# One attention-and-experts layer on one core: the order of the first loads, 16 more turns ahead of the experts, and half of the output projection moved into the last unit of attention

## The chip, the cores and the metric

The kernel runs on one core of a Trainium2 chip. A core has TensorE (matrix products and transposes, here called turns, written to PSUM, eight banks of 512 float32 in each of 128 partitions), VectorE, ScalarE, GpSimd, and SyncE, which issues the DMAs. The engines run their own instruction streams and wait for each other through semaphores. In the profile they are PE (with PEld for its weight loads), DVE, ACT, POOL and SP. The metric is the device time of one execution in microseconds (us), the median of several runs.

## The reference

One layer with two halves, on x of 2 × 2048 tokens with 256 features, all in float32:

```python
q, k, v = x @ WQ.T + bQ, x @ WK.T + bK, x @ WV.T + bV          # 16 heads of 16 features
scores  = q k / sqrt(16) + rel_bias(query - key), causal        # bias from a table, clipped at distance 511
x       = layernorm(x + softmax(scores) v @ WO.T + bO)
logits  = x @ Wr.T                                              # 4096 tokens, 48 experts
vals, idx = top_k(logits.T, 128)                                # each expert picks its 128 tokens
w       = softmax(vals)
y       = gelu(x[idx] @ W1[e, s] + b1) @ W2[e, s] + b2          # 4 slices s, of 64 outputs each
out     = layernorm(x + scatter_add(idx, y * w))
```

## The kernel before

*Start and tiles.* SyncE issues all weights and small vectors, then two tiles of x (`load_x`), 512 tokens each. TensorE waits until ten of these loads are in (`loaded_w`), turns WQ, WK, WV, WO, Wr, b1, b2 and the table, and VectorE copies each out of PSUM; it then makes the shifted bias rows (`wide`, `wide_h`), which SyncE stores and loads again as `bq`, a 2 MB table by query (`load_bias_q`). Eight tiles follow. In each, TensorE turns x, projects queries and keys (`queries_keys`, four parts) and values (`project_values`, two parts); ScalarE, VectorE and GpSimd split each part into three bfloat16 pieces, SyncE stores them (`store_split`, 6 issues for queries, 6 for keys; `store_values`), and from tile 1 on loads chunks of them in the layout of attention (`load_chunk`). A part's buffer is written again only when its store of the tile before has landed. From tile 3 (`LEAD_TILE`) the row maxima of attention's first unit are made between the projections; they are the first that read `bq`.

*Attention.* Eight units (a batch and four heads each) of 40 steps; a step is one block of 128 keys against one tile of 512 queries: score products, bias products, exponentials on ScalarE, and the product with the values of the step before. The row maxima of the next unit run beside it on TensorE and VectorE; the last unit has none beside it in its last 20 steps. Where a tile of queries ends, its output is turned, scaled and stored (`store_att`).

*Norm stage.* Eight passes (`PAIRS`), each with 128 rows of the first and second half of both batches; a batch's part of a pass is called a half. SyncE loads attended rows and x (`load_tokens`, two issues per half), TensorE turns the attended rows (`attended`), ScalarE copies, TensorE projects with WO (`project_out`), VectorE adds x and bO (summed on GpSimd), takes mean and variance, ScalarE takes the root, VectorE scales to x1, TensorE turns x1 (`turn_x1`) and makes the logits (`route`). TensorE works one pass ahead:

```python
for i in range(1, PAIRS - 1):
    project_out(i)
    turn_x1(i - 1)
    attended(i + 1)
    route(i - 1)
```

Passes 0 to 3 need only the query tiles 0 and 2 of each batch, passes 4 to 7 the tiles 1 and 3.

*Search and experts.* VectorE searches each expert's largest logits, sorts and merges them; TensorE has three short groups of turns in this stage (`turn_lists`, `turn_pairs`, `turn_sorted`) and then waits for the first gathered tokens. Each expert is a turn of its tokens, 32 records of the first product (`hidden`, L1675), the gelu on ScalarE, the second product, a turn and a scatter. In a float32 matmul the profile counts two records for one instruction; a turn is one.

Of the kernel before, what the change touches and what calls it, by code (L numbers as in the profile page):

```python
# [15 lines left out]
F32 = mybir.dt.float32  # L16
# [7 lines left out]
P = 128  # L24
# [9 lines left out]
EPS = 1e-5  # L34
# [30 lines left out]
PIECES = [(5 * e + 1) // 2 for e in range(19)] + [SEARCH]  # L65
LEAD_TILE = 3
# [89 lines left out]
def moe_layer(nc, x, WQ, bQ, WK, bK, WV, bV, WO, bO, table, Wr, W1, b1, W2, b2, out):  # L156
    ctx = ExitStack()
    with ctx:
# [6 lines left out]
        def dram(name, shape, dt):  # L165
# [39 lines left out]
            loaded_w loaded_b1 loaded_b2 zeroed consts bqk_scaled v_cleared turned turned_copied bias_step bias_stored  # L205
# [14 lines left out]
        loaded_w, zeroed, consts = s["loaded_w"], s["zeroed"], s["consts"]  # L220
# [71 lines left out]
        at_in = sc("at_in", [P, 2, 2, D], F32)  # L292
        xr = sc("xr", [P, 2, 2, D], F32)
        xb = sc("xb", [P, 2, 2, D], F32)
        atT = sc("atT", [P, 2, DT, PAIR], F32)
        res = sc("res", [P, 2, 2, D], F32)
        x1 = sc("x1", [P, 2, 2, D], F32)
        x1T = sc("x1T", [P, 2, DT, PAIR], F32)
        stats = sc("stats", [P, 4, 6], F32)
        mv = sc("mv", [P, 4, 2], F32)  # L300
        var = sc("var", [P, 4], F32)
        std = sc("std", [P, 4], F32)
        rstd = sc("rstd", [P, 4], F32)
# [29 lines left out]
        nothing = sc("nothing", [P, FT * D], F32)  # L333
        xg = sc("xg", [P, NBUF, D], F32)
# [30 lines left out]
        def _(sp):  # L365

            for n, w in enumerate((WQ, WK, WV, WO)):
                sp.dma_start(w_nat[:, n, :, :], w.rearrange("(t p) i -> p t i", p=P)).then_inc(loaded_w, 16)
            sp.dma_start(wr_nat[:, :], Wr).then_inc(loaded_w, 16)
            sp.dma_start(tab_nat[:, :, :],  # L370
                         table[MAXLEN - 1:2 * MAXLEN - 1, :].rearrange("(r p) h -> p r h", p=P)).then_inc(loaded_w, 16)
# [3 lines left out]
            with nc.allow_non_contiguous_dma(reason="two small bias vectors, one element to a partition"):  # L375
                for n, b in enumerate((bQ, bK)):
                    sp.dma_start(bqk[:, 2 * n:2 * n + 2], b.rearrange("(t p) -> p t", p=P)).then_inc(loaded_w, 16)
            for dst, b in ((bV_b, bV), (bO_b, bO)):
                sp.dma_start(dst[:, :], b.rearrange("(a n) -> a n", a=1).to_broadcast([P, D])).then_inc(loaded_w, 16)

# [4 lines left out]

            load_x(0, 0)
            load_x(1, 1)

            sp.wait_ge(s["bias_step"], 8)
            sp.dma_start(bias_dram[:, :, :], wide_h[:, :, :]).then_inc(s["bias_stored"], 16)  # L390
            sp.dma_start(biasw_dram[:, :], wide[:, :]).then_inc(s["bias_stored"], 16)
# [25 lines left out]

            sp.wait_ge(s["bias_stored"], 32)
            load_bias_q(0, 0)
# [82 lines left out]
            for n in range(2 * 4):  # L502
# [36 lines left out]
            store_att(7, 3, 1, 3)  # L539


            for u in range(2):
                sp.wait_ge(att_stored[u], 16 * 16)
# [19 lines left out]
            for u in range(2):  # L563
                load_tokens(0, u)
# [1184 lines left out]
```

## Time and profile before

| | |
|---|---|
| median of 3 runs | 1555.26 us (1554.69 to 1557.81) |
| the profiled execution's own time | 1560.67 us |
| its span, first to last instruction | 1558.3 us |
| mean granted TensorE clock in it | 0.953 |
| PE busy | 1363.0 us (87%) |
| DVE busy | 1106.8 us (71%) |
| ACT busy | 743.0 us (48%) |
| POOL busy | 243.9 us (16%) |

Up to 150 us the tiles are projected, from there to 1094 attention runs, then comes the norm stage to 1161, the search to 1242, the experts, and the last norm up to 1558. The rows shown further down come from several views: one lists instructions in order of time with the idle time of their engine before them and what ended it; one follows the chain of waits back from the last instruction; one gives busy times in chosen stretches. The clock column (PEclk) is the granted share of full speed: 1.00 is 2.4 GHz, 0.50 is 1.2 GHz.

### The profile page before, as it was taken

How to read it: one execution, taken by the hardware profiler on the slowest of the kernel's cores; microseconds unless marked ns; L12 is line 12 of the kernel's file. 1: busy time of each engine (PE TensorE's matmuls, PEld its weight loads, DVE VectorE, ACT ScalarE, POOL GpSimd, SP SyncE). 2: the span in 40 equal slices, each digit the busy share in tenths (PEclk: the TensorE clock that was granted, in tenths of full speed). 3: DMA queues.
4: the chain of work that ended last, by engine and by line, in shares of the span. 5: the costliest groups of instructions: out<-in, count | busy, mean ns of one | idle time of the engine just before them, and what ended most of it. 6: DMA issues, size and time to landing. Idle time of an engine off the chain costs nothing.

```text
span 1558.3 us, 31279 instructions
## 1 busy us (share of the span) xinstructions
PE 1363.0 (87%) x12240; PEld 663.4 (43%) x12240; DVE 1106.8 (71%) x3414; ACT 743.0 (48%) x1207; POOL 243.9 (16%) x296
## 2 busy tenths in 40 slices
PE   6898999999999999999999999999770099999980
PEld 4554333333333323333333333322660099999970
DVE  4478777777777777787778877860479878863336
ACT  2433555555555556466456456457330034444434
POOL 3322100000000000000000000000320134445434
PEclk9999999999999999999999999999885599999995
DMA  5876523122143112212212200000569268988858
GB/s 167 249 245 226 160 80 73 38 75 67 57 152 73 56 59 67 66 59 66 66 59 61 72 5 6 9 4 5 179 229 369 76 183 239 251 236 240 249 141 323
DMA packets 157043, 196.35 MB, mean 126 GB/s; under 512 B 29408, under 2 KB 117376, under 8 KB 155808
## 3 DMA queue, kind: packets, MB, share of 16 engines
q1 hardware_dynamic: 147680, 181.76, 37.9%
q0 software_dynamic: 9216, 12.59, 4.0%
q8 instruction: 97, 1.59, 0.4%
q14 instruction: 50, 0.41, 0.1%
HBM read 149.75 MB, written 48.75 MB: 127 GB/s over the span
## 4 chain that ended last, share of the span: by engine, by line
PE 74%; DVE 12%; ACT 6%; DMA 3%; issue 2%; SPq 1%; POOL 1%; ACTq 0%; DVEq 0%; POOLq 0%
PE banks L1471 15%; PE banks L1460 14%; PE banks L1418 14%; PE banks L1675 12%; PE banks L1432 5%; ACT probs L775 5%; PE banks L1690 3%; DVE dump L957 3%; PE banks L1392 2%; PE banks L1579 2%; DVE mpart L961 2%; DVE top_i L1102 1%; DVE top_v L1100 1%; DVE logits L1104 1%; PE banks L1483 1%
## 5 line engine op out<-in xcount | busy, mean ns | idle before, releaser
L775 ACT ACTIVATE probs<-banks 128x1024 f32<-128x1024 f32 (+3 forms) x640 | 538.2, 893 | 413.4 <-PE banks L1432 319.2
L957 DVE CUSTOM_DVE_ANT_0 dump<-banks,bq 128x512 f32<-128x512 f32 (+3 forms) x896 | 520.6, 630 | 144.3 <-PE banks L1460 142.3
L1460 PE MATMUL banks<-K,Q 96*128 96x512 bf16 (+3 forms) x1280 | 435.6, 351 | 17.8 <-DVE mpart L957 5.9
L1418 PE MATMUL banks<-Q,K 99*128 99x512 bf16 (+3 forms) x1280 | 402.2, 349 | 14.6 <-ACT probs L775 11.5
L1471 PE MATMUL banks<-probs,Vs 128*32 128x512 f32 (+3 forms) x2560 | 300.0, 541 | 0.2 <-ACT probs L775 0.2
L1460 PEld LDWEIGHTS banks<-K,Q 96*128 96x128 bf16 x1280 | 123.8, 97 | 320.0 <-DVE mpart L957 149.8
L961 DVE TENSOR_REDUCE mpart<-banks 128x1 f32<-128x512 f32 (+3 forms) x384 | 189.4, 551 | 53.3 <-PE banks L1460 52.8
L1675 PE MATMUL banks<-xgT,w 128*128 128x128 f32 x1536 | 195.9, 287 | 1.2 <-DVE xgT L1263 1.2
L1418 PEld LDWEIGHTS banks<-Q,K 99*128 99x128 bf16 x1280 | 121.4, 98 | 176.4 <-ACT probs L775 106.6
L1675 PEld LDWEIGHTS banks<-xgT,w 128*128 128x128 f32 x1536 | 186.8, 198 | 9.6 <-issue 9.6
L837 ACT ACTIVATE hid<-banks,b_c 128x128 f32<-128x128 f32 x384 | 109.4, 368 | 152.0 <-PE banks L1675 152.0
L633 POOL CAST m_parts<-negm 128x16 bf16<-128x16 f32 x32 | 6.3, 196 | 865.2 <-DVE negm L967 865.2
L1432 PE MATMUL banks<-bk,flip 64*32 64x512 f16 (+3 forms) x3584 | 104.2, 301 | 0.0
L1471 PEld LDWEIGHTS banks<-probs,Vs 128*32 128x32 f32 x2560 | 50.4, 108 | 92.3 <-issue 86.2
L1263 DVE COPY xgT<-banks 128x256 f32<-128x256 f32 x48 | 20.3, 423 | 87.9 <-PE banks L1663 87.9
L957 DVE DVE_READ_ACCUMULATOR2_ANT mpart<- 128x1 f32 x896 | 74.3, 83 | 0.0
L1392 PE MATMUL banks<-xT,WT 128*128 128x512 f32 x128 | 64.6, 636 | 0.9 <-ACT xT L740 0.7
L1432 PEld LDWEIGHTS banks<-bk,flip 64*32 64x32 f16 x3584 | 31.0, 88 | 67.2 <-issue 64.4
L1625 PE MATMUL banks<-ident,top_v 128*128 128x128 f32 x2 | 0.7, 374 | 63.1 <-DVE rev L1117 63.1
L745 ACT ACTIVATE parts<-banks,bqk_s 128x512 bf16<-128x512 f32 x32 | 22.0, 687 | 65.0 <-PE banks L1392 37.7
L1690 PE MATMUL banks<-hid,w 128*64 128x128 f32 x768 | 52.5, 279 | 0.0
L647 POOL TENSOR_TENSOR parts<-rest,parts 128x512 bf16<-128x512 f32 x32 | 36.7, 1158 | 94.6 <-ACT parts L750 94.6
(165 smaller groups left out, 1087.2 us busy)
## 6 DMA issues: line engine op xcount, KB each, us to landing
w<-L_ffn_W SPq DMA_DIRECT2D x48, 1024.0 KB, 6.0
bq<-bias_wide SPq DMA_DIRECT2D x8, 2048.0 KB, 8.5
w<-L_ffn_W SPq DMA_DIRECT2D x48, 256.0 KB, 9.4
v_groups<-v_st SPq DMA_DIRECT2D x8, 1024.0 KB, 7.7
Vs<-v_groups SPq DMA_DIRECT2D x8, 1024.0 KB, 4.9
q_split<-parts SPq DMA_DIRECT2D x48, 128.0 KB
k_split<-parts SPq DMA_DIRECT2D x48, 128.0 KB
Q<-q_split SPq DMA_DIRECT2D x32, 192.0 KB, 3.0
```

Source lines behind the costliest of these rows:

```text
L647: nc.gpsimd.tensor_tensor(parts[:, j, 2], rest[:, j % 2], parts[:, j, 1], ALU.subtract).then_inc(s["s3_done"], 1)
L775: nc.scalar.activation(probs[:, kt % 2, half, :, q0:QB], ps[:, 2 * half:2 * half + 2, q0:QB], ACT.Exp).then_inc(s["exp_done"], 1)
L837: nc.scalar.activation(hid[:, n % 2, j, :], ps[:, 2 + 2 * (n % 2) + j // 4, (j % 4) * P:(j % 4 + 1) * P], ACT.Gelu, bias=b1_c[:, n, j:j + ...
L957: V.tensor_tensor_reduce(out=dump[:, place, 0:width], in0=bank[:, 0:width], in1=bq_of[p][:, h, col:col + width][:, ::-1], scale=1.0, scala ...
L961: V.reduce_max(dst, bank[:, 0:width], AX.X).then_inc(s["max_done"], 1)
L1392: last = mm(ps[:, 2 + j % 2, :], lhsT=WT[:, j // 2, it, (j % 2) * P:(j % 2 + 1) * P], rhs=xT[:, n % 2, it, :], start=it == 0, stop=it == D ...
L1418: last = mm(ps[:, h, q0:QB], lhsT=Ks[p][0:ROWS + MROWS, h, kt * P:(kt + 1) * P], rhs=Qs[p][0:ROWS + MROWS, h, qb * QB + q0:(qb + 1) * QB], ...
L1432: last = mm(ps[k0:k0 + 32, h, q0:q0 + band], lhsT=flip[64 * (h % 2):64 * (h % 2) + 64, :], rhs=bk_of[p][64 * (h % 2):64 * (h % 2) + 64, h ...
L1460: mm(ring_bank(g, (t, h))[:, 0:(hi - lo) * P], lhsT=Qs[p][0:ROWS, h, i * P:(i + 1) * P], rhs=Ks[p][0:ROWS, h, lo * P:hi * P], start=True, ...
L1471: last = mm(ps[32 * h:32 * h + 32, 6, q0:QB], lhsT=Vs_of[p][:, kt, h, :], rhs=probs[:, kt % 2, h // 2, h % 2, q0:QB], start=kt == 0, stop= ...
L1675: last = mm(ps[:, 2 + 2 * (n % 2) + m // 4, (m % 4) * P:(m % 4 + 1) * P], lhsT=w1_of[w][:, sl, it, :].rearrange("p (c j) -> p c j", j=2)[: ...
L1690: last = mm(ps[64 * side:64 * side + 64, 1, h * P:(h + 1) * P], lhsT=w2_of[w][:, sl, j * KO:(j + 1) * KO], rhs=hid[:, n % 2, 2 * sl + j, : ...
```

## The change

Three things are changed.

1. *The start.* Every load has a semaphore of its own and stands in the order of use: WQ, the first tile of x, WK, bQ and bK, WV, the table, bV, the second tile of x, then WO, Wr, b1, b2, bO. TensorE turns WQ, x, WK, WV and the table, each behind its own load, and goes on with the first tile. The making of the bias rows on VectorE (`bias_wide`) stands in tile 0 behind the first values; the turns of WO, Wr, b1 and b2 (`turn_later_weights`, `keep_later_weights`) stand at the end of tile 0. SyncE stores the bias rows in tile 0 between the stores of queries and keys, and issues the load of `bq` behind the keys' store, ahead of the values' store.
2. *The last unit.* The turns of attended rows and the output projections of passes 0 to 3 (`EARLY` = 4, eight halves) stand in the steps 28 to 36 of unit 7, one half a step (`early_pe`, `early_dve`): a half is turned in one step and projected in the next, in the three banks that the row maxima used. VectorE makes the copy, the sum, the mean and the variance there. SyncE loads these halves during the unit. Behind attention one root serves the four passes, VectorE scales them one after the other (`scale_rows`; x1 has four buffers, x1T two), TensorE turns and routes them, and passes 4 to 7 follow as before; the load of pass 4 waits for the last unit's last store.
3. *Ahead of the experts.* TensorE makes 16 turns of the identity into a bank that nobody reads, behind `turn_sorted(0)`.

```diff
+EARLY, EARLY_STEP = 4, 28
...
+        x1 = sc("x1", [P, EARLY, 2, 2, D], F32)
+        x1T = sc("x1T", [P, 2, 2, DT, PAIR], F32)
...
+            load_w(0, WQ, s["loaded_wq"])
+            load_x(0, 0)
+            load_w(1, WK, s["loaded_wk"])
+            with nc.allow_non_contiguous_dma(reason="two small bias vectors, one element to a partition"):
+                for n, b in enumerate((bQ, bK)):
+                    sp.dma_start(bqk[:, 2 * n:2 * n + 2], b.rearrange("(t p) -> p t", p=P)
+                                 ).then_inc(s["loaded_bqk"], 16)
+            load_w(2, WV, s["loaded_wv"])
             sp.dma_start(tab_nat[:, :, :],
...
+            load_x(1, 1)
+            load_w(3, WO, s["loaded_wo"])
+            sp.dma_start(wr_nat[:, :], Wr).then_inc(s["loaded_wr"], 16)
...
+            def store_bias():
+                sp.wait_ge(s["bias_step"], 8)
+                sp.dma_start(biasw_dram[:, :], wide[:, :]).then_inc(s["bias_stored"], 16)
+                sp.dma_start(bias_dram[:, :, :], wide_h[:, :, :]).then_inc(s["bias_stored"], 16)
...
                 store_split(n, 0)
                 store_split(n, 1)
+                if n == 0:
+                    store_bias()
                 store_split(n, 2)
                 if n in (4, 6):
                     store_rows(0, (n - 4) // 2)
                 store_split(n, 3)
+                if n == 0:
+                    sp.wait_ge(s["bias_stored"], 32)
+                    load_bias_q(0, 0)
                 store_values(n)
...
+            sp.wait_ge(att_stored[0], 16 * 16)
             for u in range(2):
                 load_tokens(0, u)
-            next_tokens(1)
-            for i in range(0, PAIRS - 2):
+            for i in range(1, EARLY):
+                next_tokens(i)
+            store_att(7, 3, 1, 3)
+            for u in range(2):
+                store_x1(0, u)
+            sp.wait_ge(att_stored[1], 16 * 16)
+            next_tokens(EARLY)
+            for i in range(1, EARLY):
+                for u in range(2):
+                    store_x1(i, u)
+            next_tokens(EARLY + 1)
+            for i in range(EARLY, PAIRS - 2):
                 next_tokens(i + 2)
...
+            act.wait_ge(s["var_done"], 1)
+            nc.scalar.activation(std[:, :, :], var[:, :, :], ACT.Sqrt).then_inc(s["std_done"], 1)
+            turn_x1(0)
+            for i in range(1, EARLY):
+                turn_x1(i)
+                keep_logits(i - 1)
+            keep_logits(EARLY - 1)
+            turn_attended(EARLY)
+            turn_attended(EARLY + 1)
...
+            def early_dve(k):
+                if k < 2 * EARLY:
+                    dve.wait_ge(s["at_turned"], k + 1)
+                    V.tensor_copy(atT[:, k % 2].rearrange("p t c -> p (t c)"), ps[:, RING[k % 2], :]
+                                  ).then_inc(s["at_copied"], 1)
+                if k > 0:
+                    sum_half((k - 1) // 2, (k - 1) % 2, ps[:, RING[2], :])
+                    mean_half((k - 1) // 2, (k - 1) % 2)
...
                 keep_values(n, 0)
+                if n == 0:
+                    bias_wide()
...
                 keep_values(n, 1)
+                if n == 0:
+                    keep_later_weights()
...
+            def scale_rows(i):
+                j = i % EARLY
+                for u in range(2):
+                    if i >= EARLY:
+                        dve.wait_ge(x1_stored[u], 16 * (i - EARLY + 1))
+                        dve.wait_ge(s["x1_turned"], 2 * (i - EARLY) + u + 1)
+                    for v in range(2):
+                        last = V.tensor_scalar(x1[:, j, u, v], res[:, j, u, v], mv[:, j, 2 * u + v, 0:1],
+                                               rstd[:, j, 2 * u + v:2 * u + v + 1], ALU.subtract, ALU.mult)
+                    last.then_inc(s["x1_done"], 1)
...
+            def turn_later_weights():
+                pe.wait_ge(s["loaded_wo"], 16)
+                pe.wait_ge(turned_copied, 3)
+                turn_w(3, 4)
+                pe.wait_ge(s["loaded_wr"], 16)
+                pe.wait_ge(s["bias_step"], 1)
...
+            def turn_attended(i, u, bank):
+                pe.wait_ge(at_loaded[u], 16 * i + 16)
+                for it in range(DT):
+                    for v in range(2):
+                        last = tp(bank[:, it * PAIR + v * P:it * PAIR + (v + 1) * P],
+                                  at_in[:, u, v, it * P:(it + 1) * P], ident[:, :])
+                last.then_inc(s["at_turned"], 1)
+
+            def project_half(i, u, bank):
+                pe.wait_ge(s["at_copied"], 2 * i + u + 1)
+                for v in range(2):
+                    for it in range(DT):
+                        last = mm(bank[:, v * D:(v + 1) * D], lhsT=atT[:, u, it, v * P:(v + 1) * P],
+                                  rhs=WOT[:, it, :], start=it == 0, stop=it == DT - 1)
+                last.then_inc(s["y_ready"], 1)
+
+            def early_pe(k):
+
+                if k < 2 * EARLY:
+                    if k == 0:
+                        pe.wait_ge(s["att_done"], NQB * GROUPS - 1)
+                        pe.wait_ge(s["m_copied"], NQB * GROUPS)
+                    wait(pe, s["at_copied"], k - 1)
+                    turn_attended(k // 2, k % 2, ps[:, RING[k % 2], :])
+                if k > 0:
+                    wait(pe, s["res_done"], k - 1)
+                    project_half((k - 1) // 2, (k - 1) % 2, ps[:, RING[2], :])
 
...
+            pe.wait_ge(s["loaded_wq"], 16)
+            turn_w(0, 4)
             turn_x(0)
+            pe.wait_ge(s["loaded_wk"], 16)
+            turn_w(1, 5)
+            pe.wait_ge(s["loaded_wv"], 16)
+            turn_w(2, 6)
+            turn_table()
+            pe.wait_ge(turned_copied, 3)
             for n in range(8):
+                if n == LEAD_TILE:
+                    pe.wait_ge(turned_copied, 7)
...
-            pe.wait_ge(s["att_done"], NQB * GROUPS - 1)
+            pe.wait_ge(s["res_done"], 2 * EARLY)
...
-            attended(0)
-            project_out(0)
-            attended(1)
-            for i in range(1, PAIRS - 1):
+            turn_x1(0)
+            for i in range(1, EARLY):
+                turn_x1(i)
+                route(i - 1)
+            route(EARLY - 1)
+            attended(EARLY)
+            project_out(EARLY)
+            attended(EARLY + 1)
...
             turn_sorted(0, ps[:, 2, :])
+            for n in range(16):
+                tp(ps[:, 3, (n % 4) * P:(n % 4 + 1) * P], ident[:, :], ident[:, :])
             pe.wait_ge(s["top_read"], 3)
```

## Rows read from the trace of the kernel before

**Rows 1.** The chain that ended last, by engine (page, whole span)

```profile
PE 74%; DVE 12%; ACT 6%; DMA 3%; issue 2%; SPq 1%; POOL 1%; ACTq 0%; DVEq 0%; POOLq 0%
```

**Rows 2.** The start in order of time: start us, us, engine, line, operation [idle]

```profile
0.72 0.46 SPq L368 DMA_DIRECT2D w_nat<-L_attn_WQ  x1
...
6.73 0.98 SPq L383 DMA_DIRECT2D x_sb<-L_attn_x  x2
...
11.16 3.64 PE L1356 MATMUL banks<-ident,w_nat 128*128 128x128 f32 x16 [11.16 <-DMA bO_b<-L_attn_bO]
...
17.40 0.68 DVE L893 COPY tabT<-banks 16x512 f32<-16x512 f32 x1 [0.23 <-PE banks L1372]
...
20.80 6.65 PE L1392 MATMUL banks<-xT,WT 128*128 128x512 f32 x8 [0.67 <-ACT xT L740]
...
21.71 0.11 DVE L907 MEMSET wide_h<- 16x64 uint32 x1
```

**Rows 3.** Stretches: length, busy time by engine, PEclk, DMA share, GB/s

```profile
26.00:34.00 8.00, 8.00 (x31) 5.00 (x30) 2.50 (x5) 4.05 (x7) 2.29 (x2) 1.00 0.94 322
...
46.00:51.00 5.00, 5.00 (x17) 2.88 (x17) 0.94 (x3) 0.62 (x1) 2.25 (x2) 1.00 0.56 185
```

**Rows 4.** Tiles 0 to 2 in order of time, columns as before

```profile
24.34 0.38 SPq L415 DMA_DIRECT2D bq<-bias_wide  x1
...
39.66 0.47 SPq L433 DMA_DIRECT2D v_groups<-v_st  x1
...
41.14 7.07 SPq L427 DMA_DIRECT2D q_split<-parts  x6
...
51.09 0.69 ACT L745 ACTIVATE parts<-banks,bqk_s 128x512 bf16<-128x512 f32 x1 [4.25 <-DMA q_split<-parts]
```

**Rows 5.** One step of the last unit in order of time (TensorE)

```profile
1064.24 1.04 PE L1418 MATMUL banks<-Q,K 99*128 99x512 bf16 x4
...
1065.21 1.07 PE L1471 MATMUL banks<-probs,Vs 128*32 128x512 f32 x8
```

**Rows 6.** A stretch of the last unit, columns as in rows 3

```profile
1066.20:1086.80 20.60, 19.09 (x180) 3.77 (x176) 0.00 (x0) 15.24 (x17) 0.00 (x0) 1.00 0.01 2
```

**Rows 7.** Attention's end, norm stage's start, in order of time

```profile
1093.25 0.43 PE L1471 MATMUL banks<-probs,Vs 128*32 128x128 f32 x8 [0.16 <-ACT probs L775]
...
1095.61 0.42 DVE L989 TENSOR_TENSOR att<-banks,recip 128x256 f32<-128x256 f32 x1
...
1100.99 1.08 PE L1569 MATMUL banks<-ident,at_in 128*128 128x128 f32 x4 [5.77 <-DMA at_in<-attended]
...
1104.36 5.81 PE L1579 MATMUL banks<-WOT,atT 128*128 128x256 f32 x16
...
1113.48 1.38 DVE L1078 TENSOR_SCALAR x<-res,mv,rstd 128x256 f32<-128x256 f32 x4
```

**Rows 8.** Chain of waits, norm stage to search: start us, us, what

```profile
1124.29 3.65 PE banks L1579 x16
...
1127.94 0.87 PE banks L1588 x8
...
1129.68 1.01 PE banks L1600 x32
...
1153.61 0.69 DVE res L1058
...
1161.33 1.24 DVE top_v L1100
```

**Rows 9.** Landing of the norm stage's loads of attended rows

```profile
DMA to landing us min/median/max: 2.5/3.3/5.1
```

**Rows 10.** The first two experts in order of time (TensorE)

```profile
1245.84 0.68 PE L1663 MATMUL banks<-ident,xg 128*128 128x128 f32 x2 [5.91 <-DMA xg<-normed,idx_c]
...
1247.12 6.25 PE L1675 MATMUL banks<-xgT,w 128*128 128x128 f32 x32 [0.61 <-DVE xgT L1263]
...
1254.21 4.01 PE L1675 MATMUL banks<-xgT,w 128*128 128x128 f32 x32 [0.61 <-DVE xgT L1263]
```

More of the change, by code:

```diff
@@ L374, in _ @@
             sp.dma_start(b2_nat[:, :], b2.rearrange("e s k -> e (s k)")).then_inc(s["loaded_b2"], 16)
[L375 to L379, printed above, removed]
-            def load_x(n, u):
-                sp.dma_start(x_sb[:, u], x.rearrange("b t d -> (b t) d")[bass.ds(n * QB, QB), :].rearrange(
-                    "(a p) d -> p a d", p=P)).then_inc(x_loaded[u], 16)
[L386 to L391, printed above, removed]
+            sp.dma_start(bO_b[:, :], bO.rearrange("(a n) -> a n", a=1).to_broadcast([P, D])
+                         ).then_inc(s["loaded_bo"], 16)
+            def store_bias():
+                sp.wait_ge(s["bias_step"], 8)
+                sp.dma_start(biasw_dram[:, :], wide[:, :]).then_inc(s["bias_stored"], 16)
+                sp.dma_start(bias_dram[:, :, :], wide_h[:, :, :]).then_inc(s["bias_stored"], 16)
             def load_chunk(hg, p, c):
@@ L1069, in norm1 @@
-                dve.wait_ge(s["std_done"], i + 1)
-                V.reciprocal(rstd[:, :], std[:, :]).then_inc(s["ln_rstd"], 1)
-                dve.wait_ge(s["ln_rstd"], i + 1)
-                for u in range(2):
-                    if not (isinstance(i, int) and i == 0):
-                        dve.wait_ge(x1_stored[u], 16 * i)
-                        dve.wait_ge(s["x1_turned"], 2 * i + u - 1)
-                    for v in range(2):
-                        last = V.tensor_scalar(x1[:, u, v], res[:, u, v], mv[:, 2 * u + v, 0:1],
-                                               rstd[:, 2 * u + v:2 * u + v + 1], ALU.subtract, ALU.mult)
-                    last.then_inc(s["x1_done"], 1)
@@ L1084, in _ @@
+            V.reciprocal(rstd[:, :, :], std[:, :, :]).then_inc(s["ln_rstd"], 1)
+            dve.wait_ge(s["ln_rstd"], 1)
+            for i in range(EARLY):
+                scale_rows(i)
+            for i in range(EARLY, PAIRS):
                 norm1(i)
@@ L1373, in _, with turn_table @@
-            last.then_inc(turned, 1)
-            pe.wait_ge(turned_copied, 7)
-            pe.wait_ge(s["bias_step"], 1)
+            def turn_table():
+                pe.wait_ge(s["loaded_table"], 16)
+                for r in range(4):
+                    last = tp(ps[0:H, 7, r * P:(r + 1) * P], tab_nat[:, r, :], ident[:, :])
+                last.then_inc(turned, 1)
+            def turn_later_weights():
[5 more added lines that the diff above has]
+                for it in range(DT):
+                    last = tp(ps[:, 7, it * E:(it + 1) * E], wr_nat[:, it * P:(it + 1) * P], ident[0:E, 0:E])
+                last.then_inc(turned, 1)
+                pe.wait_ge(s["loaded_b1"], 16)
+                for j in range(2):
+                    for r in range(2):
+                        tp(ps[:, 5, (2 * j + r) * 96:(2 * j + r + 1) * 96], b1_nat[:, r, j::2], ident[0:96, 0:96])
+                pe.wait_ge(s["loaded_b2"], 16)
+                for h in range(2):
+                    last = tp(ps[:, 5, 4 * 96 + h * E:4 * 96 + (h + 1) * E], b2_nat[:, h * P:(h + 1) * P],
+                              ident[0:E, 0:E])
+                last.then_inc(turned, 1)
@@ L1605, in _ @@
             pe.wait_ge(s["att_done"], 32)
[L1607 to L1610 removed]
+            turn_x1(0)
[6 more added lines that the diff above has]
+            attended(EARLY + 1)
+            for i in range(EARLY + 1, PAIRS - 1):
                 project_out(i)
```

226 lines of the change are left out of this document (114 added, 112 removed).

## The prediction

> **What bounds the kernel now.** I read the chain of waits on the page first, then the start in order of time, then the stretch from the last unit of attention to the experts. The chain is TensorE's for 74% of the span [rows 1]. So a microsecond of TensorE time put into a stretch where TensorE sets the pace costs a microsecond, and an idle stretch of TensorE is where something can be won. Three such stretches lie where the change works.
>
> *The start.* Fourteen loads are issued from 0.72 to 7.71 us, x last; TensorE's first instruction waits for the last bias vector and begins at 11.16; the first projection of queries begins at 20.80 [rows 2]. Its 8 records take 6.65 us, 0.83 each, and the 16 turns of the weights 3.64, 0.23 each [rows 2]; the turns of one pass of the norm stage take 0.87 for 8, 0.11 each [rows 8]. So TensorE runs at the lower level (1.2 GHz) in all of the start, whatever level the clock column shows there. From 26 to 34 us the DMA engines are full (322 GB/s) [rows 3]: that is the 2 MB bias table `bq`, issued at 24.34 [rows 4], which nobody waits for before tile 3.
>
> *Tiles 1 to 4.* Here the transfers set the pace. ScalarE is ready for tile 2, but waits 4.25 us until 51.09 for the store of tile 1's queries; SyncE's six issues of that store take 7.07 us from 41.14, behind the store of the values at 39.66 [rows 4].
>
> *The seam behind attention.* The last product with the values begins at 1093.25 and ends at 1093.68; the attended rows are scaled at 1095.61; TensorE then sits idle for 5.77 us until the stored rows are back at 1100.99, and its clock has fallen by then: the first 16 records of the output projection take 5.81 us, later ones 3.65 [rows 7, 8]. From there on TensorE is saturated: a pass is 3.65 projection, 0.87 turn of x1, 0.87 turn of the attended rows, 1.01 logits, 6.40 in all [rows 8]. The search for the largest logits begins at 1161.33 [rows 8], 67.65 us behind the end of attention.
>
> *Ahead of the experts.* TensorE waits 5.91 us for the first gathered tokens; their turn takes 0.68 us, and the first expert's 32 records 6.25 us, where the second's take 4.01 [rows 10].
>
> **The change part by part.** The sum is made against the profiled execution's own time, 1560.67 us (span 1558.3); the median of the runs is 1555.26, 5.4 lower, and the difference is carried over to it.
>
> *Front, gained.* WQ is issued at 0.72 and x's first half right behind it, so x should be in by about 5 us (a landing takes 2.5 to 5.1 us in the norm stage's loads [rows 9]). From there the turns decide: x 8 × 0.23 = 1.8, WK and WV 0.9 each, the table 4 × 0.24 = 1.0, and a copy of 0.7 behind WV beside the table's turns. The first projection begins near 10.9 instead of 20.80: −9.9.
>
> *Front, given back.* The bias work on VectorE, 17.40 to 21.82 [rows 2], lay ahead of the first tile's results; now its 4.4 us stand in tile 0 between the first values and the third part. Behind it wait that part, ScalarE's and GpSimd's copies of it, and the store of tile 0's keys. The 12 later turns (WO, Wr, b1, b2: 12 × 0.11 = 1.3 us at the upper level) stand ahead of tile 1's projections. Worked through in order, tile 1's first projection begins about 26.6, which is 8.4 earlier than before, so 1.5 is lost. More is lost on the queue. SyncE now waits for the bias inside tile 0, stores it there, and issues `bq` behind tile 0's keys and ahead of the values' store, near 31. Its 2 MB take 2.10 MB / 322 GB/s = 6.5 us [rows 3], and they stand ahead of the store that ScalarE waits for in tile 2. From the values' store to that release were 51.09 − 39.66 = 11.4 us [rows 4]; with a values' store at 31.5 it is 31.5 + 11.4 + 6.5 = 49.4, only 1.7 earlier than 51.09. SyncE's own chain has a little more room, because GpSimd's part of tile 1 is done 8 us earlier, so stores can flow while the table still does. Bounds: −9.9, if the stores find room beside `bq` (in 46 to 51 us they use only 185 of the 322 GB/s [rows 3]), and −9.9 + 4.4 + 6.5 = +1.0, if both moved pieces cost their whole length. I take −3.0, near the release worked out. What is behind tile 4 moves with it.
>
> *Last unit, added.* Eight halves of passes 0 to 3 are turned and projected in the steps 28 to 36 of the last unit. A step of that unit is 4 score records and 8 value records, 1.04 and 1.07 us [rows 5], and VectorE has nothing left to do in it. TensorE is the busiest engine there already: 19.09 of 20.60 us between 1066.2 and 1086.8, ScalarE 15.24 [rows 6]. A half adds 4 turns (0.43) and 8 projection records (1.83) by the steady rows [rows 8], 8 × 2.26 = 18.1 us. With these the steps no longer wait for the exponentials, which are over long before the next step. So the new length is the bare work: 8 steps of 1.87 (0.22 per score record, 1.0 for the values, as the pitch of the rows gives them), 2.1 of bias records in the five steps that have them, 18.1 added: 35.2 instead of 20.6, +14.6. VectorE's share of a half (two 512-wide operations of 0.69, the mean and variance) is about 2.3 us in a step of 4.2, and the rows that the first half needs are stored at the unit's third tile, three steps of 2.1 us ahead of the first turn at 1066.2. Bounds: +12 (19.09 busy us taken as the real work, minus the ends that overlap) and +18.1 (no gap is filled).
>
> *Behind attention, removed.* Counted from the end of the last values' product: the attended rows are done at 2.35 as before. The square root's table load of 1.28 us now lies beside that. VectorE then scales four passes, 16 × 0.345 = 5.5 us [rows 7], from 2.7 to 8.2; TensorE begins at 3.4 with the turns of x1 and, with four times 0.87 + 1.01 and waits for ScalarE's copies, ends the fourth logits at 12.0. The last rows' store, and the load of pass 4 behind it, issued at about 4.6 and landing within 5 us, are hidden under this. Then turn 0.87, copy, projection to 16.9; from there to the end of the eighth projection three turns, three projections, two x1 turns and two logits of passes 4 to 7, 17.4 us and 0.25 of copy: 34.6. The tail behind the last projection stays 1161.33 − 1153.61 = 7.7 [rows 8]. So 42.3 instead of 67.65: −25.4. Bounds: −22, if the loads of passes 4 and 5, which are now issued one turn ahead instead of two, come late by some 1.5 us each; −27, if scaling and turning interleave without waits.
>
> Of the two parts together −10.8 is left. The projection is only moved, at its full price; what goes is the idle and slow stretch at the seam.
>
> *Turns ahead of the experts.* 16 turns at 0.23 are 3.6 us from about 1239.9 in the old count, over 2 us ahead of the first tokens at 1245.84 [rows 10]: they cost nothing. Do they lift the clock? In the start TensorE had made 28 turns between 11.16 and 17.4, almost without a pause, and the next matmuls still took 0.83 each [rows 2]. By that row turns alone did not lift it. I take 0; the other end is −2.5 (6.25 to 4.01, and 0.68 to 0.39).
>
> The Trainium skill, "TensorE: Matmul & The Clock Gate", Part 1, says that sustained activity of the engine releases the throttle, whatever the instructions. By that rule the sum would be lower by those 2.5; the start of this trace differs, and I follow the trace.
>
> Sum: −3.0 + 14.6 − 25.4 + 0 = −13.8, 1546.9 against the profiled 1560.67, and 1541.5 against the median.
>
> **The rivals.**
> 1. *The front gain is kept whole.* `bq` flows beside the stores, which leave over a third of the engines' bandwidth unused; −9.9 instead of −3.0: 1534.6. Against it: ScalarE's wait for a store already ends tile 1.
> 2. *The front gain is eaten up.* The bias steps and `bq` cost their full length: +1.0 instead of −3.0, 1545.5.
> 3. *The turns do lift the clock:* −2.5 more, 1539.0. For it: the clock does rise in the middle of the first expert's records [rows 10], so it only needs to come sooner. Against it: the start's row. This is the skill's rule as a case of its own.
> 4. *Slower: each early half waits for its load.* A half's buffer is loaded again only after its turn, GpSimd's sum (1.26 us) and SyncE's two issues (0.83), and lands 2.5 to 5.1 us later [rows 9]: 4.6 to 7.2 us, beside 8.4 for the two halves between. It decides from the point where that loop is longer than 8.4. To end 0.2% slower than before the eight halves would have to lose 16.9 us, 2.1 each, a loop of 12.6. The price makes 1559. The DMA engines are nearly idle in this unit, so little speaks for it.
>
> **How the numbers follow.** Forecast 0.47, rival 1 0.17, rival 2 0.12, rival 3 0.18, rival 4 0.06. Within 0.2% (3.1 us, about what a measurement of this kernel tells from no change) falls only the corner in which rival 2 meets the upper bounds of the last unit and the norm stage (+1.0 + 18.1 − 22 = −2.9); I take 0.07 for it, out of the first three cases. That leaves 0.87 faster, 0.06 slower. The range reaches to rival 1 with 3 us to spare, 1531, and to rival 2 with 7 us of the last unit's and norm stage's bounds, 1552.
>
> **What would show it.** Front: the first projection at 10 to 12 us (right); the wait for the store in tile 2 ending at 47 to 50 (by rival 1 near 41). Last unit: 33 to 38 us from its first early turn to the step behind the last, with no wait for a load. Seam: 41 to 44 us from the last value product to the search, no projection record at the lower level. Experts: the first 32 records at 6.25 us (by rival 3 near 4.0). I am wrong if TensorE waits for loads among the early halves, or if the front's shift at the first score product of the first unit is not between 1 and 6 us.

## The result, and the profile of the changed kernel

The changed kernel takes 1540.26 us (median of 4 runs, 1536.52 to 1541.20), the kernel before 1556.26 (4 runs beside it, 1554.69 to 1557.81). The ratio is 0.9893 with a 95% interval of [0.9869, 0.9916], that is 16.7 us less (13.1 to 20.4). The forecast was 1541.5.

The two profiled executions lie far out: before's 1560.67 is above all four of its runs, the changed kernel's 1536.52 (span 1534.6) is the lowest of its four. Their difference of 24 us is more than the change, so one pair of profiles can't be used to size its parts. Later runs give the same stretches several times, and the table goes by means, each over the profiles that have the stretch as it was before or as the change makes it.

| stretch, ended by | predicted | mean of profiles | this pair |
|---|---|---|---|
| front: span's start to the last row maximum of attention | −3.0 | −5.3 (1042.9 of 5 to 1037.6 of 8) | −10.2 |
| last unit: to the copy of the last output | +14.6 | +14.4 (48.2 of 5 to 62.6 of 8) | +14.4 |
| seam: to the first search for the largest | −25.4 | −22.4 (67.5 of 5 to 45.1 of 7) | −23.5 |
| search to the last gelu of the experts | 0 | −0.2 (349.6 of 6 to 349.4 of 6) | −0.9 |
| last gelu to the span's end | not in the sum | −3.4 (47.0 of 3 to 43.6 of 8) | −3.6 |
| sum | −13.8 | −16.9 | −23.8 |

The chain of waits on the changed kernel's page is still TensorE's [rows 1]:

```profile
PE 75%; DVE 13%; ACT 5%; DMA 2%; issue 2%; SPq 1%; POOL 1%; ACTq 0%; DVEq 0%; POOLq 0%
```

Its start in order of time (start us, us, engine, line, operation, idle before and releaser), against [rows 2, 4]:

```profile
1.23 0.45 SPq L375 DMA_DIRECT2D x_sb<-L_attn_x  x1
...
9.97 3.70 PE L1466 MATMUL banks<-xT,WT 128*128 128x512 f32 x8
...
26.72 0.47 SPq L427 DMA_DIRECT2D bq<-bias_wide  x1
27.23 0.51 SPq L442 DMA_DIRECT2D v_groups<-v_st  x1
...
29.14 9.58 SPq L436 DMA_DIRECT2D q_split<-parts  x6
...
42.40 0.69 ACT L765 ACTIVATE parts<-banks,bqk_s 128x512 bf16<-128x512 f32 x1 [7.56 <-DMA q_split<-parts]
```

The first projection starts at 9.97 instead of 20.80, and its 8 records take 3.70 us where the profile of before has 6.65. The issues of tile 1's store, behind `bq` and the values, take 9.58 us instead of 7.07. ScalarE's wait in tile 2 grows from 4.25 to 7.56 us, but it ends at 42.40, not at 51.09.

The last unit and the seam behind it, same view, against [rows 7, 8]:

```profile
1055.98 0.66 PE L1564 MATMUL banks<-ident,at_in 128*128 128x128 f32 x4
...
1089.81 1.99 PE L1572 MATMUL banks<-WOT,atT 128*128 128x256 f32 x8
1091.64 0.81 PE L1492 MATMUL banks<-Q,K 99*128 99x384 bf16 x4
...
1097.46 0.42 PE L1545 MATMUL banks<-probs,Vs 128*32 128x128 f32 x8 [0.16 <-ACT probs L795]
...
1101.32 3.31 PE L1695 MATMUL banks<-ident,x 128*128 128x128 f32 x16 [1.90 <-DVE x L1127]
1104.56 1.46 PE L1706 MATMUL banks<-x1T,WrT 128*32 128x128 f32 x32
...
1110.57 1.08 PE L1706 MATMUL banks<-x1T,WrT 128*32 128x128 f32 x32 [0.48 <-ACT logits L827]
...
1111.58 1.09 PE L1564 MATMUL banks<-ident,at_in 128*128 128x128 f32 x8
...
1130.84 3.72 PE L1572 MATMUL banks<-WOT,atT 128*128 128x256 f32 x16
...
1142.05 1.23 DVE L1167 MAX8 top_v<-logits 128x8 f32<-128x1024 f32 x1 [2.83 <-ACT logits L827]
```

The stretches of the early steps and of the seam (columns as in rows 3), first of the changed kernel, then the seam of the kernel before:

```profile
1055.98:1090.75 34.77, 34.77 (x272) 19.13 (x269) 17.38 (x43) 16.13 (x17) 9.75 (x8) 1.00 0.31 96
1097.90:1142.00 44.10, 37.29 (x420) 30.76 (x420) 27.08 (x84) 18.49 (x46) 11.11 (x9) 0.96 0.61 195
```

```profile
1093.70:1161.30 67.60, 56.36 (x516) 47.45 (x516) 42.06 (x131) 22.50 (x57) 21.27 (x17) 0.91 0.59 189
```

In the early steps TensorE is busy for all of the 34.77 us, and on to the next step's scores at 1091.64, 35.7 us from the first early turn: nothing waits for a load. At the seam TensorE's busy time falls by 19.1 us and its idle time from 11.2 to 6.8. So most of what the seam loses is work that was moved away, and the rest is an idle stretch that was filled.

The turns ahead of the experts, TensorE in order of time and then stretches of 2 us, against [rows 10]:

```profile
1220.54 3.67 PE L1756 MATMUL banks<-ident 128*128 128x128 f32 x16
1226.54 0.49 PE L1776 MATMUL banks<-ident,xg 128*128 128x128 f32 x2 [2.32 <-DMA xg<-normed,idx_c]
1227.63 5.53 PE L1788 MATMUL banks<-xgT,w 128*128 128x128 f32 x32 [0.61 <-DVE xgT L1330]
```

```profile
1222.00:1224.00 2.00, 2.00 (x11) 1.81 (x9) 0.72 (x8) 0.23 (x1) 0.71 (x1) 0.50 0.00 0
1224.00:1226.00 2.00, 0.21 (x2) 0.00 (x0) 0.77 (x5) 0.00 (x0) 1.77 (x3) 0.78 0.20 66
1226.00:1228.00 2.00, 0.85 (x5) 0.72 (x6) 0.87 (x6) 1.28 (x1) 1.39 (x3) 1.00 0.22 66
1228.00:1230.00 2.00, 2.00 (x12) 2.00 (x12) 0.00 (x0) 0.00 (x0) 1.69 (x2) 0.57 0.43 129
```

The granted clock is 0.50 while the turns run and 0.78 in the stretch in which they end: in this profile it rose as they ended. TensorE then waits 2.32 us for the tokens, and in 1228 to 1230, with the first expert's records running, the clock is back at 0.57.

### The profile page after: what moved, and what is told of

It is laid out like the page before. It is cut to its first block, busy times and chain, and to the rows that moved or that the text cites. A ratio compares the mean times of both kernels' runs of the same rounds, so it can differ in the third digit from the quotient of the medians.

```text
span 1534.6 us, 31306 instructions
## 1 busy us (share of the span) xinstructions
PE 1359.3 (89%) x12256; PEld 663.9 (43%) x12256; DVE 1107.8 (72%) x3416; ACT 740.5 (48%) x1196; POOL 244.3 (16%) x296
## 4 chain that ended last, share of the span: by engine, by line
PE 75%; DVE 13%; ACT 5%; DMA 2%; issue 2%; SPq 1%; POOL 1%; ACTq 0%; DVEq 0%; POOLq 0%
PE banks L1545 16%; PE banks L1534 14%; PE banks L1492 14%; PE banks L1788 12%; PE banks L1506 5%; ACT probs L795 4%; DVE dump L993 3%; PE banks L1803 3%; PE banks L1466 2%; DVE mpart L997 2%; PE banks L1572 2%; DVE top_i L1169 1%; DVE top_v L1167 1%; DMA q_split<-parts 1%; DVE logits L1171 1%
## 5 line engine op out<-in xcount | busy, mean ns | idle before, releaser
L1466 PE MATMUL banks<-xT,WT 128*128 128x512 f32 x128 | 61.5, 611 | 2.5 <-DVE rest L956 2.5
L715 POOL DMA_INDIRECT xg<-normed,idx_c x48 | 47.7, 994 | 22.8 <-issue 12.1
```

Source lines behind the costliest of these rows:

```text
L715: nc.gpsimd.indirect_dma_start(out=xg[:, j % NBUF], out_offset=None, in_=x1_dram, in_offset=bass.IndirectOffsetOnAxis(ap=idx_c[:, j % NIDX ...
L1466: last = mm(ps[:, 2 + j % 2, :], lhsT=WT[:, j // 2, it, (j % 2) * P:(j % 2 + 1) * P], rhs=xT[:, n % 2, it, :], start=it == 0, stop=it == D ...
```

## The experiments

The first four take the change apart: A is the sizes that the pair of profiles shows, B those that speak against it.

**The start alone.** The kernel before with the change's loads, turns and bias work in the start.

```diff
-            pe.wait_ge(loaded_w, 16 * 10)
...
+            pe.wait_ge(s["loaded_wq"], 16)
+            turn_w(0, 4)
             turn_x(0)
...
```

> The start alone (loads, turns, bias rows in tile 0), the rest as before. Theory A: the start carries most of the gain; the first projection comes near 10 us at the full clock, and attention begins 9 to 10 us earlier, so the time is 9 to 10 us lower than before. Theory B (the prediction's term): the bias table in the queue takes most of it back, 3 us lower.

1551.80 us, ratio 0.9958 [0.9943, 0.9973], 6.5 us less (4.2 to 8.9). Neither number holds: the start is worth two thirds of what the pair of profiles showed, and twice the prediction's term.

**The last unit alone.** The kernel before with the early passes and the new seam.

```diff
+EARLY, EARLY_STEP = 4, 28
...
+                    if g == GROUPS - 1 and EARLY_STEP <= t <= EARLY_STEP + 2 * EARLY:
+                        early_pe(t - EARLY_STEP)
```

> The last unit alone, start and experts as before. Theory A: the last unit grows by 14 to 15 us and the stretch from the last value product to the search shrinks by 23 to 24, so 9 us lower than before. Theory B: the part gives nothing by itself, and what the profile shows at the seam comes with the earlier start: within 3 us of before.

1546.96 us, ratio 0.9934 [0.9919, 0.9950], 10.3 us less (7.8 to 12.6): A, within its uncertainty. Its profile has the unit at 62.6 us and the seam at 44.3, and also the short stretch behind the last gelu (43.3 us), where the start alone still has 46.9; so that part of the gain came with the last unit's edit. Start and unit alone make 16.8, the change 16.7: they add up.

**The 16 turns alone,** in the kernel before, and **the change without them:**

```diff
+            for n in range(16):
+                tp(ps[:, 3, (n % 4) * P:(n % 4 + 1) * P], ident[:, :], ident[:, :])
```

> The 16 turns alone. Theory A: they lift the clock, but it falls again before the first expert is done, because TensorE is idle behind them; the first expert's records take between 4.0 and 6.3 us, and the time is lower by 0 to 1 us, not to be told from before. Theory B: the clock is kept and 2.5 us are gained.

> The changed kernel without the 16 turns. Theory A: the first expert's records take 6.2 us again, and the time is that of the changed kernel plus 0 to 1 us, 18 to 19 us lower than before (9 to 10 of the start and 9 of the last unit). Theory B: the two parts share a gain, and the sum is below 16 us.

Alone 1558.26 us, ratio 1.0010 [0.9999, 1.0021]; the change without them 1541.76, ratio 0.9895 [0.9879, 0.9910], which is 16.3 us less (14.0 to 18.8), as much as with them; 18 to 19 were expected. The turns change nothing that can be measured. The first expert takes 5.53 to 6.68 us in six profiles with 16 turns and 5.60 to 6.57 in six without any. In the profile of the turns alone the clock does not rise at all, against both theories (TensorE in order of time, then stretches of 2 us):

```profile
1235.85 3.67 PE L1645 MATMUL banks<-ident 128*128 128x128 f32 x16
1241.82 0.67 PE L1665 MATMUL banks<-ident,xg 128*128 128x128 f32 x2 [2.29 <-DMA xg<-normed,idx_c]
1243.10 6.19 PE L1677 MATMUL banks<-xgT,w 128*128 128x128 f32 x32 [0.61 <-DVE xgT L1263]
```

```profile
1238.00:1240.00 2.00, 1.53 (x8) 1.12 (x6) 0.07 (x1) 0.23 (x1) 1.33 (x2) 0.50 0.00 0
1240.00:1242.00 2.00, 0.18 (x1) 0.21 (x2) 1.01 (x5) 0.36 (x1) 1.53 (x3) 0.50 0.23 66
```

Of the six profiles with 16 turns, the clock rises near their end in four and stays at 0.50 in two, this one and that of pass 4's turn below.

The same kernel has the old start, and its profile shows something else there (TensorE in order of time):

```profile
11.18 3.65 PE L1356 MATMUL banks<-ident,w_nat 128*128 128x128 f32 x16 [11.18 <-DMA bO_b<-L_attn_bO]
...
17.67 1.07 PE L1384 MATMUL banks<-ident,x_sb 128*128 128x128 f32 x8 [0.91 <-DVE b2T L890]
19.46 3.70 PE L1392 MATMUL banks<-xT,WT 128*128 128x512 f32 x8 [0.73 <-ACT xT L740]
```

The same turns as in [rows 2], and here x's 8 turns take 0.13 us each and the projection 3.70 us: by these durations the clock is up. Of five profiles with the old start (this one, before, the last unit alone, and two below) the projection took 3.70 in three, 6.04 in one and 6.65 in before's. The profile that the prediction read was one of the two at the lower level. The clock column shows 1.00 from 4 to 30 us in all of them but the one with 6.04, so there the level can only be read from the durations.

**28 turns instead of 16.**

```diff
-            for n in range(16):
+            for n in range(28):
                 tp(ps[:, 3, (n % 4) * P:(n % 4 + 1) * P], ident[:, :], ident[:, :])
```

> 28 turns instead of 16 ahead of the experts, all else as in the changed kernel. Theory A: the granted clock rose to 1.00 just as the 16 turns ended (1224.7 us) and fell again in the pause of 2.3 us before the first tokens' turn; 12 more turns bridge that pause, so the first expert's 32 records take about 4.0 us instead of 5.53, the tokens' turn 0.39 to 0.49, and the time is 1.5 us below the changed kernel's (ratio to before near 0.988). Theory B: the clock's rise does not hang on the number of turns; first expert 5.5 to 6.3 and the same time within 1 us, or up to 0.7 us more where the turns run into the tokens' turn.

1539.17 us, ratio 0.9881 [0.9864, 0.9898]. TensorE in order of time:

```profile
1223.69 5.72 PE L1756 MATMUL banks<-ident 128*128 128x128 f32 x28
1229.73 0.48 PE L1776 MATMUL banks<-ident,xg 128*128 128x128 f32 x2 [0.32 <-DMA xg<-normed,idx_c]
1230.81 4.01 PE L1788 MATMUL banks<-xgT,w 128*128 128x128 f32 x32 [0.61 <-DVE xgT L1330]
```

Theory A holds in the profile: the pause is 0.32 us, the first expert takes 4.01, and from the search to the last gelu it takes 347.5 us, where six profiles with 16 turns have 348.9 to 350.3. The timed ratios of the two overlap, so the 2 us are shown by the stretch alone.

**The bias work ahead of tile 0.**

```diff
+            bias_wide()
+
             def rest_of(n, j):
...
-                if n == 0:
-                    bias_wide()
```

(on SyncE the store of the bias and the load of `bq` go ahead of the tiles likewise)

> The changed kernel with the bias work on VectorE, the bias store and the load of bq ahead of tile 0 instead of inside it. Theory A (the prediction's: the bias work and bq inside tile 0 give back a part of what the earlier start gained): the values' stores keep the old pace from tile 0 to tile 1 (about 12.8 us instead of 15.4), and the first exponential of attention comes 2 to 3.6 us earlier than in the changed kernel (136.2 to 138.5 in three runs). Theory B (the transfers of the tiles set the pace by themselves): tile 0's first results come up to 4 us later and the first exponential is where it was, within 1 us, or later; the time is unchanged or up to 3 us more.

1540.84 us, ratio 0.9898 [0.9882, 0.9914]. SyncE in order of time:

```profile
16.85 0.38 SPq L427 DMA_DIRECT2D bq<-bias_wide  x1
...
29.40 0.61 SPq L442 DMA_DIRECT2D v_groups<-v_st  x1
...
41.32 0.49 SPq L442 DMA_DIRECT2D v_groups<-v_st  x1
```

The pace from tile 0's values to tile 1's is 11.92 us, where the new start has 15.42 to 15.95; so far A. But tile 0's values come at 29.40 instead of 27.23, and the first exponential of attention at 136.7 is inside the 136.2 to 139.2 of the eight other profiles of the new start. The bias work costs about as much ahead of tile 0 as in it, and moving it gains nothing: B for the time.

**Two passes in the last unit instead of four.**

```diff
-EARLY, EARLY_STEP = 4, 28
+EARLY, EARLY_STEP = 2, 28
...
```

(x1 keeps its four buffers, and the waits on them follow)

> Two passes in the last unit of attention instead of four (5 steps with early work instead of 9). Theory A (the price of a moved pass is its own work, the gain behind attention is in part per pass): last unit longer by 7 to 8 us instead of 14.4; the end of attention to the search 54 to 57 us instead of 44.1 (six passes of about 6.4 behind the first logits, and a wait for pass 2's rows that two passes' logits do not cover); so 3 to 5 us slower than the changed kernel. Theory B (all the gain behind attention is the covered wait at the seam and the clock, which two passes cover as well as four): the search 44 to 47 us behind the end of attention, so 5 to 7 us faster than the changed kernel.

1543.25 us, ratio 0.9909 [0.9893, 0.9926]. The seam, from the last copy of an output to the search (columns as in rows 3):

```profile
1094.90:1149.40 54.50, 46.07 (x468) 38.30 (x468) 35.43 (x108) 20.81 (x52) 16.23 (x13) 0.97 0.62 196
```

The last unit is 7.8 us longer than before instead of 14.4, and the seam takes 54.5 instead of 45.1: theory A. The time is 2 to 3 us above the changed kernel's, and the intervals overlap; B's 5 to 7 us faster is excluded. Two passes fewer give back 6.6 us in the unit and cost 9.4 behind it. Each moved pass is bought at 3.6 us and saves more, so the gain is no mere covering of the first wait.

**Pass 4 turned behind the second logits.**

```diff
-            for i in range(1, EARLY):
+            for i in range(1, EARLY - 1):
                 turn_x1(i)
                 route(i - 1)
-            route(EARLY - 1)
             attended(EARLY)
+            turn_x1(EARLY - 1)
+            route(EARLY - 2)
+            pe.wait_ge(s["x1_copied"], 2 * EARLY)
             project_out(EARLY)
+            route(EARLY - 1)
...
```

> The changed kernel with pass 4's rows turned behind the second logits instead of behind the fourth, and its projection ahead of the fourth logits. Theory A: at the seam TensorE and ScalarE hand the four passes' x1 and logits to and fro (turn, copy, logits, copy), pass 4's loaded rows lie ready from about 1106 and wait for that until 1111.6; turned earlier, the search comes 3 to 5 us sooner (39 to 41 us behind the end of attention instead of 44.1) and the time falls by as much. Theory B: the loads of the rows (attended, x with its bias at 1110.5) set pass 4's sums anyway; 0 to 1.5 us.

1541.41 us, ratio 0.9904 [0.9880, 0.9928]. In order of time:

```profile
1109.76 1.09 PE L1566 MATMUL banks<-ident,at_in 128*128 128x128 f32 x8
...
1114.75 0.69 DVE L1035 TENSOR_TENSOR res<-banks,xb 128x512 f32<-128x512 f32 x1 [7.43 <-PE banks L1574]
...
1143.35 1.23 DVE L1169 MAX8 top_v<-logits 128x8 f32<-128x1024 f32 x1 [3.43 <-ACT logits L827]
```

Counted from the last copy of an output (1099.58 here, 1097.95 in the changed kernel), pass 4's turn starts 3.4 us sooner and its first sum 1.9 sooner, its last sum 0.9 sooner, but the search only 0.3 sooner (43.8 against 44.1). Theory B in size, and not in its reason: the loads did not hold the first sum. The saved wait is given back from pass to pass; by what is not shown.

**A wait in the final norm, and 80 unused bytes,** each in the kernel before. Its stretch behind the last gelu is 3.6 us longer than the changed kernel's, though no line of the final norm was changed. Two rows of before in order of time, and then VectorE's shift in each kernel (count, ns min/median/max, first and last start):

```profile
1532.98 4.82 POOL L731 TENSOR_TENSOR fin<-fin,fin_odd 128x1024 f32<-128x1024 f32 x2 [0.16 <-DMA fin_odd<-summed_odd]
...
1535.49 2.34 DVE L1331 SCALAR_TENSOR_TENSOR fshift<-fmv,frstd 128x4 f32<-128x4 f32 x1
```

```profile
L1331 DVE SCALAR_TENSOR_TENSOR fshift<-fmv,frstd x8: 161/164/2349, 1533.0 to 1552.3; 128x4 f32<-128x4 f32 x8
```

```profile
L1398 DVE SCALAR_TENSOR_TENSOR fshift<-fmv,frstd x8: 161/161/164, 1512.0 to 1528.2; 128x4 f32<-128x4 f32 x8
```

Two of the eight shifts of before (4 elements wide) take 2.34 us instead of 0.16, as long as GpSimd's sum that runs beside them; none does in the changed kernel.

```diff
                 pool.wait_ge(acc_loaded[c], 32)
+                if c > 2:
+                    pool.wait_ge(s["fin_shift"], c - 2)
```

> The kernel before, with one wait more in the final norm: GpSimd begins its sum of chunk k (from the fourth) only when VectorE has done the shift of chunk k-3. Theory A: the last 47.1 us of the kernel before (from the last gelu to the end) are longer than the changed kernel's 43.6 because VectorE's shifts twice meet GpSimd's next sum and take 2.34 us instead of 0.16; with the wait no shift is longer than 0.2 us, the stretch takes 43.3 to 43.8 us, and the time falls by 3 to 4 us. Theory B: the difference in the stretch has another cause, the wait only moves the loss to GpSimd: 46.5 to 47.5 us, the same time within 1 us.

```diff
         rstd = sc("rstd", [P, 4], F32)
+        pad = sc("pad", [P, 20], F32)
```

> The kernel before, with 80 bytes per partition that nothing uses ahead of the tiles of the search and the final norm, so that these lie at other addresses. Theory A: whether the shifts meet GpSimd's sums hangs on where the tiles lie (the change moved them): no shift over 0.2 us and 43.3 to 43.8 us from the last gelu to the end, 3.5 us faster. Theory B: it hangs on the moments at which the two engines come free: one or two long shifts as before, 45.4 to 47.1 us, same time within 2 us.

The wait: 1554.71 us, ratio 0.9986 [0.9971, 1.0001], stretch 43.8. The bytes: 1553.83 us, ratio 0.9970 [0.9958, 0.9983], 4.7 us less (2.6 to 6.5), stretch 42.8, and no long shift:

```profile
L1332 DVE SCALAR_TENSOR_TENSOR fshift<-fmv,frstd x8: 161/162/164, 1528.4 to 1544.0; 128x4 f32<-128x4 f32 x8
```

Both take the long shifts away, and both stretches are shorter, by 3.3 and 4.3 us; the first one's time is not told from no change, the second one's is. Over all fourteen profiles the stretch is 42.8 to 43.9 us without a long shift (44.9 in the version with the wait and 28 turns below), 45.4 and 46.9 with one, 46.9 and 47.2 with two. So the long shifts, 2.2 us each, go with most of the difference and are its likely cause, and in these profiles tiles at other addresses are enough to lose them. They are not all of it: the start alone has one long shift and still 46.9 us, since its last sum begins 20.1 us behind its first, against 18.5 in before. Nor do addresses alone decide: the kernel with two passes has its final tiles where the changed kernel has them, and shows one long shift in its profile. What the traces do show is the order at each meeting: all six long shifts begin 7 to 38 ns behind the start of one of GpSimd's sums, and the short ones begin between sums, or ahead of the next sum's start (one of them 2 ns behind it). What shifts the two engines by so little stays open.

**The changed kernel with 28 turns and that wait, and the changed kernel once more** beside it. The edits are those above.

> The changed kernel with 28 turns ahead of the experts and the wait in the final norm. If both hold: first expert's 32 records 4.0 us, last gelu to the end 43.3 to 43.8 us, no long shift; 1.5 us below the changed kernel by the turns, and up to 1.2 us more on the average of runs in which one shift is long: 1537 to 1539.5, ratio to before 0.987 to 0.989. If the turns' gain was chance: the changed kernel's time within 0.7 us.

> The changed kernel once more, beside the version with 28 turns on the same chip, and for a second profile of it. Expected: ratio to before 0.989 to 0.990; first projection near 9.9, ScalarE's wait for the store in tile 2 ending at 42 to 43, first exponential of attention at 136 to 139 (the starts of this order so far), end of attention to the search 44 to 46.5 us, the clock risen at the end of the 16 turns or not (5.5 to 6.1 us for the first expert).

1540.96 us, ratio 0.9884 [0.9860, 0.9909], and 1541.19 us, ratio 0.9890 [0.9865, 0.9915]: no difference, and the first is not at the 1537 to 1539.5 expected. The first expert takes 4.01 us again with 28 turns, and 6.68 with 16, more than the 6.1 expected at most. This time the 28 turns end 1.46 us ahead of the tokens' turn, and the granted clock stays at 1.00 through that pause too:

```profile
1225.10 4.51 PE L1758 MATMUL banks<-ident 128*128 128x128 f32 x28
...
1231.06 0.48 PE L1778 MATMUL banks<-ident,xg 128*128 128x128 f32 x2 [1.46 <-DMA xg<-normed,idx_c]
```

But the wait in the final norm takes back 1.3 us of the 2 that the turns gain in their stretch: behind the last gelu it takes 44.9 us instead of 43.6. GpSimd's fourth sum, in this version:

```profile
1516.20 2.35 POOL L753 TENSOR_TENSOR fin<-fin,fin_odd 128x1024 f32<-128x1024 f32 x1 [0.45 <-DVE fshift L1400]
```

Five of its sums wait for a shift now and begin 0.45 to 0.74 us behind the one before, where most of the changed kernel's gaps are 0.20 to 0.22. No version was measurably faster than the changed kernel; the nearest is 28 turns without that wait.

## Why the time came out near the forecast

By the means of the profiles the sum was 3 us short: −16.9 beside −13.8. Front and seam were off by −2.3 and +3.0, and cancel; that is luck. The 3 us are the tail, −3.4, which the sum did not have.

1. *Front, gained:* −9.9 and a first projection near 10.9 were forecast; it starts at 9.97 (9.8 to 10.2 in the nine profiles of the new start), against 19.3 to 20.8 for the old one. The size held, though the terms shown (5 + 1.8 + 1.8 + 1.0 + 0.7) make 10.3, not 10.9.
2. *Front, given back:* the step that failed. Tile 1's first projection was put at 26.6 and comes at 22.95; the values' store at 31.5, and comes at 27.23; the release in tile 2 at 49.4, and comes at 42.40 to 42.97 in eight profiles. Of these 7 us, 4.3 are tile 0's chain, and 2.7 are `bq`: from the values' store to the release it takes 15.2 us, 3.8 above the old 11.4 and not 6.5. The first projection itself comes 0.9 earlier than forecast. The rest of the chain was read from an execution whose first 8 records take 6.65 us; they take 3.70 to 3.86 in all nine profiles of the new start, behind turns that still take 0.24 each, and 3.70 in three of five of the old. Against the old start's release in other executions (47.9 to 48.3, and 51.09 only in before's) the gain there is 5.4 (48.0 of four to 42.7 of eight). The first exponential shows 5.6 (143.3 of five to 137.7 of eight). The first score product, for which the prediction named 1 to 6 us, moves by 9.6 in this pair (143.42 to 133.80) and by 5.7 in the means (140.9 to 135.2). In before's profiled execution, from which the sum was made, the front ended 2.7 us later than the mean of five. The term was −5.3, not −3.0, and neither rival 1's −9.9 nor rival 2's +1.0.
3. *Last unit:* +14.6 forecast, +14.4 measured, the early steps 35.7 us against 35.2, no wait for a load. Right, by its own working; rival 4 fell with it.
4. *Seam:* −25.4 forecast, −22.4 the mean, −23.5 in the pair; the other end, −22, is nearer the mean. Counted from the end of the last values' product (1097.88), the turns of x1 begin at 3.4, as forecast, but pass 4's turn, next on TensorE behind the fourth logits, starts at 13.7 (1111.58) and not at 12.0. Between the two the term had each record at the upper level. In the profile the granted clock is 0.50 from 1102 to 1105, behind 3.4 us in which TensorE made four turns: the 16 turns of passes 0 and 1 take 3.2 us to the start of the first logits, 0.20 each and not 0.11, and these logits 1.39 and not 1.01. The 16 turns take 3.2 to 3.7 us in all seven profiles of this seam. VectorE's scaling paces them as well (its first eight end at 1103.1), and TensorE waits 0.48 us for ScalarE's copy of logits ahead of the fourth, so the clock's share of the 1.7 us is not separated. From there to the last projection's end are 23.0 us instead of 22.6, and then 7.5 instead of 7.7. Other executions took up to 46.5, with 0.6 to 1.1 us of TensorE's waits for the loads of the attended rows in them.
5. *Turns ahead of the experts:* 0 forecast, −0.2 measured. Right in size, wrong in its reason. "By that row turns alone did not lift it" rested on one execution, one of the two of five in which they had not. With 16 turns the clock rises near their end in four profiles of six, and is back at 0.50 in the first expert, behind a pause of 2.3 to 2.7 us; in the other two it stays at 0.50. The Trainium skill's "TensorE: Matmul & The Clock Gate", Part 1, by which activity of the engine releases the throttle, agrees with the stretch at 1224 (0.78) and with the 28 turns (4.01 us); the two profiles at 0.50 show that 16 turns did not always do it. The prediction should have kept rival 3 as a matter of the pause, not of the kind of instruction.
6. *Tail:* not in the sum, −3.4. Nothing in the edits names the final norm, and the rows of before that show it (two shifts of 2.34 us) were not read. The rule of "SBUF — State Buffer", Who interferes with whom, in the Trainium skill, that a VectorE instruction with two inputs in SBUF contends with a GpSimd one that reads SBUF, and that the second to come waits for the whole of the first, fits: the shift has two inputs, and it takes 2.34 us when it begins 7 to 38 ns behind a sum of 2.34.

## What to carry to other kernels

Size the parts of a change from landmarks in several profiles: here one pair shows 24 us where the runs show 16.7, and the one execution read had its start at the lower clock. To keep the clock up, let the extra work reach close to the moment at which the real work starts: ending 2.3 us ahead of it gave nothing, ending 0.3 or 1.5 us ahead kept the clock in one profile each, and neither shows in the total time. After moving work across a seam, look there for records at the lower level, too. When tiles are added or moved, compare the stretches that were not touched too, for an operation that is far above its own median.

## What the runs showed that was not expected

- The same instructions in the same start ran at different levels in different executions: 3.70, 6.04 or 6.65 us for the first 8 projection records.
- In four of six profiles the clock rose near the end of 16 turns (3.4 to 3.7 us), was at 1.00 through a pause of 2.3 to 2.7 us, and fell when the next records ran; in two it stayed at 0.50 throughout. Behind 28 turns it stayed at 1.00 through pauses of 0.32 and 1.46 us.
- A VectorE operation on 4 elements per partition took 2.34 us beside a GpSimd sum of 2.34 us, and 80 bytes that nothing uses took this away, with 4.7 us of the time (2.6 to 6.5). A few tens of ns in the order of the two starts made the difference.
